# Routed expert tiles of 128 slots with adding stores, and the down products one place later in TensorE's order

## The edit

Routed tiles have 128 slots, so there are 44. The ten shared tiles all run first, and store into the output itself. A slot row carries two more values, the token's number and its weight. ScalarE multiplies a routed result by that weight, and GpSimd adds it into the output by an indirect store that adds, one after the other, with the token numbers read from the slot tile; padding slots point at spare rows. The mixing stage goes. On TensorE the order of the routed stage becomes gate/up 0, down 1, gate/up 1, down 2, transpose, gate/up 2, down 0, where down 1 and down 2 belong to the tile before that of the gate/up products. Before it was gate/up 0, down 2, gate/up 1, down 0, transpose, gate/up 2, down 1. The two last late weights are loaded at shared steps 7 and 8.

```diff
-SLOT_TILES = (TOP * ROWS + ROUTED * (FFN_TILE - 1)) // FFN_TILE
-SLOTS = SLOT_TILES * FFN_TILE
+ROUTED_TILE = 128
+SLOT_TILES = (TOP * ROWS + ROUTED * (ROUTED_TILE - 1)) // ROUTED_TILE
+SLOTS = SLOT_TILES * ROUTED_TILE
+SLOT_HALVES = ROUTED_TILE // P
+SLOT_COLS = DIM + 2
+SLOT_ID, SLOT_WEIGHT = DIM, DIM + 1
...
-SHARED_EARLY = 6
-SHARED_LATE = ROWS // FFN_TILE - SHARED_EARLY
-PHASES = (("shared", SHARED_EARLY, FFN_TILE), ("routed", SLOT_TILES, FFN_TILE),
-          ("shared", SHARED_LATE, FFN_TILE), ("shared", 1, ROWS % FFN_TILE))
-STARTS = [sum(p[1] for p in PHASES[:n]) for n in range(len(PHASES))]
-FIRST_TOKEN = [0, 0, SHARED_EARLY * FFN_TILE, (SHARED_EARLY + SHARED_LATE) * FFN_TILE]
+SHARED_TILES = -(-ROWS // FFN_TILE)
+LAST_SHARED = ROWS - (SHARED_TILES - 1) * FFN_TILE
+PHASES = (("shared", SHARED_TILES), ("routed", SLOT_TILES))
+STARTS = (0, SHARED_TILES)
 
 GATES = (0, 512, 1024)
 UPS = (256, 768, 1280)
 
-ALL_TILES = sum(p[1] for p in PHASES)
-
-LATE_AT = {2: (16, 17), 3: (18, 19), 5: (20, 21, 22, 23)}
+LATE_AT = {2: (16, 17), 3: (18, 19), 7: (20, 21), 8: (22, 23)}
...
+def width_of(phase, t):
+    if PHASES[phase][0] == "routed":
+        return ROUTED_TILE
+    return FFN_TILE if t.k < SHARED_TILES - 1 else LAST_SHARED
+
+
+FIRST_ROUTED = Tile((0, 0), STARTS[1], STARTS[1], False, True)
...
+        def store_shared(t):
+            halves = width_of(0, t) // P
+            sp.wait_ge(y_out, t.n + 1)
+            sp.dma_start(out[bass.ds(t.k * FFN_TILE, halves * P), :].rearrange("(s p) d -> p s d", p=P),
+                         yo[:, t.slot, 0:halves]).then_inc(y_stored[t.slot], 16)
+
+        def load_slots(t):
+            if t.step is None or t.step >= 1:
+                sp.wait_ge(y_out, t.n - 1)
+            if t.step is None or t.step >= 2:
+                sp.wait_ge(ids_ready, t.k - 1)
+            sp.dma_start(xg[:, t.slot, 0:SLOT_HALVES],
+                         xslot_d[bass.ds(t.k * ROUTED_TILE, ROUTED_TILE), :].rearrange("(s p) d -> p s d", p=P)
+                         ).then_inc(xg_loaded[1][t.slot], 16)
+
+        def load_first_slots(t):
+            if t.step == SHARED_TILES - 1:
+                sp.wait_ge(scattered, 16 * TOP * TILES)
+                load_slots(FIRST_ROUTED)
+
+        def load_later_slots(t):
+            if t.step != 0:
+                load_slots(t)
...
-        for phase, (kind, count, _) in enumerate(PHASES):
-            if kind == "routed":
-                sp.wait_ge(scattered, 16 * TOP * TILES)
-            early = [(0, load_late_pieces)] if phase == 0 else []
-            pipeline(sp, count, [(0, load_input(phase))] + early + [(2, store_result(phase))], STARTS[phase], phase == 0)
-            if phase == 1:
-
-                sp.wait_ge(late_ready, PIECES - LATE_FIRST)
-        for stored, count in stored_counts(y_stored, ALL_TILES):
-            sp.wait_ge(stored, count)
-        for t in range(TILES):
-            if t >= 2:
-                sp.wait_ge(half_mixed, t - 1)
-            sp.dma_start(base_t[:, t % 2], rows_of(shared_d, t)).then_inc(base_loaded[t % 2], 16)
-            if t:
-                sp.wait_ge(mixed_ready, t)
-                sp.dma_start(rows_of(out, t - 1), mixed[:, (t - 1) % 2]).then_inc(out_stored[(t - 1) % 2], 16)
-        sp.wait_ge(mixed_ready, TILES)
-        sp.dma_start(rows_of(out, TILES - 1), mixed[:, (TILES - 1) % 2]).then_inc(out_stored[(TILES - 1) % 2], 16)
-        for stored, count in stored_counts(out_stored, TILES):
+        pipeline(sp, SHARED_TILES, [(0, load_residual_pair), (0, load_late_pieces), (2, store_shared), (1, load_first_slots)],
+                 STARTS[0], True)
+        pipeline(sp, SLOT_TILES, [(0, load_later_slots)], STARTS[1], True)
+        for stored, count in stored_counts(y_stored, SHARED_TILES):
...
+        pool.wait_ge(route_loaded, 16 * 6)
+        nc.gpsimd.tensor_copy(xn_all[:, :, SLOT_ID], token_ids[:]).then_inc(token_ids_placed, 1)
+        pool.wait_ge(token_ids_placed, 1)
         pool.wait_ge(pos_ready, 1)
-        for t in range(TILES):
-            for choice in range(TOP):
+        pool.wait_ge(weight_ready, 1)
+        for choice in range(TOP):
+            if choice:
+                pool.wait_ge(scattered, 16 * TILES * choice)
+            nc.gpsimd.tensor_scalar(xn_all[:, :, SLOT_WEIGHT], weight[:, choice], 1 / (W_SCALE * H_SCALE), 1.0,
+                                    ALU.mult, ALU.mult).then_inc(weight_placed, 1)
+            pool.wait_ge(weight_placed, choice + 1)
+            for t in range(TILES):
                 pool.indirect_dma_start(xslot_d[:], bass.IndirectOffsetOnAxis(ap=pos[:, choice, t:t + 1], axis=0),
                                         xn_all[:, t], None).then_inc(scattered, 16)
 
-        pool.wait_ge(late_ready, PIECES - LATE_FIRST)
-        for stored, count in stored_counts(y_stored, STARTS[2]):
-            pool.wait_ge(stored, count)
-        for t in range(TILES):
-            if t >= 2:
-                pool.wait_ge(mixed_ready, t - 1)
-            for choice in range(TOP):
-                pool.indirect_dma_start(picked[:, t % 2, choice], None, yslot_d[:],
-                                        bass.IndirectOffsetOnAxis(ap=pos[:, choice, t:t + 1], axis=0)
-                                        ).then_inc(gathered[t % 2], 16)
+        def add_results(t):
+
+            pool.wait_ge(y_out, t.n + 1)
+            pool.wait_ge(ids_ready, t.k + 1)
+            if t.step == 0:
+                pool.wait_ge(spare_zero, 16)
+                for stored, count in stored_counts(y_stored, SHARED_TILES):
+                    pool.wait_ge(stored, count)
+            else:
+                pool.wait_ge(added, 16 * SLOT_HALVES * t.k)
+            for half in range(SLOT_HALVES):
+                pool.indirect_dma_start(out[:], bass.IndirectOffsetOnAxis(ap=ids[:, t.slot, half:half + 1], axis=0),
+                                        yo[:, t.slot, half], None, compute_op=ALU.add).then_inc(added, 16)
+
+        def slot_ids(t):
+            if t.step == 0:
+                pool.wait_ge(late_ready, PIECES - LATE_FIRST)
+            pool.wait_ge(xg_loaded[1][t.slot], 16 * (t.k_turn + 1))
+            if t.step is None or t.step >= 2:
+                pool.wait_ge(added, 16 * SLOT_HALVES * (t.k - 1))
+            nc.gpsimd.tensor_copy(ids[:, t.slot, 0:SLOT_HALVES], xg[:, t.slot, 0:SLOT_HALVES, SLOT_ID]
+                                  ).then_inc(ids_ready, 1)
+
+        pipeline(pool, SLOT_TILES, [(2, add_results), (0, slot_ids)], STARTS[1], True)
+        pool.wait_ge(added, 16 * SLOT_HALVES * SLOT_TILES)
...
         def routed_results(t):
             act.wait_ge(down_made, t.n + 1)
-            act.wait_ge(y_stored[t.slot], 16 * t.turn)
-            nc.scalar.activation(yo[:, t.slot], banks[:, 5:7, 0:DIM], ACT.Copy, scale=1 / (W_SCALE * H_SCALE)
-                                 ).then_inc(y_out, 1)
+            if t.step == 0 or t.step == 1:
+                act.wait_ge(y_stored[t.slot], 16 * SHARED_TILES // 2)
+            else:
+                act.wait_ge(added, 16 * SLOT_HALVES * (t.k - 1))
+            for half in range(SLOT_HALVES):
+                last = nc.scalar.activation(yo[:, t.slot, half], banks[:, 5 + half, 0:DIM], ACT.Identity,
+                                            scale=xg[:, t.slot, half, SLOT_WEIGHT:SLOT_WEIGHT + 1])
+            last.then_inc(y_out, 1)
...
+        pipeline(act, SHARED_TILES, stages(0, [(0, high_late_pieces)], []) + [(1, first_high_xh)], STARTS[0], True)
+        pipeline(act, SLOT_TILES, stages(1, [(2, routed_results), (0, later_high_xh)], []), STARTS[1])
...
-        def combine(t):
-
-            dve.wait_ge(gathered[t % 2], 32 * (t // 2 + 1))
-            dve.wait_ge(base_loaded[t % 2], 16 * (t // 2 + 1))
-            if t >= 2:
-                dve.wait_ge(out_stored[t % 2], 16 * (t // 2))
-            nc.vector.scalar_tensor_tensor(out=mixed[:, t % 2], in0=picked[:, t % 2, 0], scalar=weight[:, 0, t:t + 1],
-                                           in1=base_t[:, t % 2], op0=ALU.mult, op1=ALU.add).then_inc(half_mixed, 1)
-            dve.wait_ge(half_mixed, t + 1)
-            nc.vector.scalar_tensor_tensor(out=mixed[:, t % 2], in0=picked[:, t % 2, 1], scalar=weight[:, 1, t:t + 1],
-                                           in1=mixed[:, t % 2], op0=ALU.mult, op1=ALU.add).then_inc(mixed_ready, 1)
...
+        pipeline(dve, SHARED_TILES, stages(0, [(0, low_late_pieces)], [(1, finish_routing), (1, first_low_xh)],
+                                           [(2, shared_results)]), STARTS[0], True)
+        pipeline(dve, SLOT_TILES, stages(1, [(0, later_low_xh)], [], []), STARTS[1])
...
         def down(phase, q):
-            kind, _, width = PHASES[phase]
+            kind = PHASES[phase][0]
 
             def stage(t):
-                pieces = expert_pieces(phase, t) if q == 2 else current["pieces"]
+                width = width_of(phase, t)
```

(146 more changed lines are left out.)

60 lines of the change are left out of this document (36 added, 24 removed).

## The computation

```python
h = concatenate([cls_tok, tokens(x)])                      # (64, 38, 256)
h = h + attention(layernorm(h))
x = layernorm(h)
expert = lambda x, g, u, d: (silu(x @ g.T) * (x @ u.T)) @ d.T   # 256 -> 704 -> 256
probs = softmax(x @ wr.T + rb)                             # 7 routed experts
scores, idx = top_k(probs, 2); scores = scores / scores.sum()
out = expert(x, sg, su, sd)
for e in range(7):
    out = out + w[..., e:e+1] * expert(x, rg[e], ru[e], rd[e])
return h + out
```

## Where the time went without the edit

| what | us |
|---|---|
| median of three runs | 985.36 |
| lowest, highest | 985.12, 985.50 |
| span of the profiled execution | 983.5 |
| one routed tile of 256 slots (load of the slots at 708.34, the next at 720.58) | 12.24 |
| last product on TensorE ends | 923.5 |
| silu / high half on ScalarE, 128x256 | 0.383 / 0.416 |
| product on VectorE, 128x256 | 0.424 |
| scatter of one tile (GpSimd), x38 | 1.107 |
| slot load, 256 KB, from issue to landing (median) | 2.8 |
| load of a 128 KB tile of shared rows, from issue to landing (median) | 2.2 |
| gather of 128 rows in the mixing stage, from issue to landing (median) | 2.8 |

### Profiler output for the unedited kernel

One profiled execution on the slowest core, in us unless ns is written; L12 is line 12 of the kernel. 1 busy time (PEld: TensorE's weight loads), 2 busy tenths in 40 slices (PEclk: granted clock), 3 DMA queues, 4 the chain that ended last, 5 costly groups with the idle time before them and its releaser, 6 DMA issues.

```text
span 983.5 us, 18999 instructions
## 1 busy us (share of the span) xinstructions
PE 713.5 (73%) x6420; PEld 576.4 (59%) x6420; DVE 464.7 (47%) x1009; ACT 369.5 (38%) x654; POOL 120.8 (12%) x123
## 2 busy tenths in 40 slices
PE   3656664788888872348685599999999999999400
PEld 2444442567776662226564478888888888878300
DVE  4688772265555552565443334444434444434333
ACT  3465652345445442333233233333333333333100
POOL 2010111000000000000771000000000000010165
PEclk9899996778888876557798789999999999999855
DMA  5223226533333222551555101111111111111265
GB/s 157 69 95 102 90 70 220 159 90 91 91 91 90 90 87 65 174 167 38 176 189 182 43 23 44 44 43 43 43 43 43 43 43 43 43 55 44 70 183 154
DMA packets 76223, 89.17 MB, mean 91 GB/s; under 512 B 26372, under 2 KB 66220, under 8 KB 76052
## 3 DMA queue, kind: packets, MB, share of 16 engines
q1 hardware_dynamic: 70916, 72.05, 23.4%
q0 software_dynamic: 5264, 16.52, 5.1%
HBM read 53.02 MB, written 33.03 MB: 87 GB/s over the span
## 4 chain that ended last, share of the span: by engine, by line
PE 35%; DVE 18%; DMA 17%; issue 9%; ACT 8%; POOL 6%; SPq 3%; DVEq 2%; ACTq 1%; POOLq 0%
PE banks L1254 17%; PE banks L1273 7%; DMA xg<-xslot_d 6%; POOL xslot_d L525 4%; DMA attn_d<-ob 4%; PE banks L1086 3%; DMA picked<-yslot_d,pos 3%; PE banks L1158 2%; PE banks L1126 2%; SPq L376 2%; PE banks L1220 2%; ACT silu L693 2%; DVE prod L986 2%; ACT expert_w L641 1%; DVE q L837 1%
## 5 line engine op out<-in xcount | busy, mean ns | idle before, releaser
L1254 PE MATMUL banks<-xh,expert_w 128*128 128x256 f16 x1650 | 195.3, 275 | 1.5 <-DVE xh L972 1.5
L1273 PE MATMUL banks<-expert_w,hT 128*128 (+3 forms) x1242 | 160.0, 276 | 38.0 <-DVE hT L1001 37.2
L1254 PEld LDWEIGHTS banks<-xh,expert_w 128*128 x1650 | 160.8, 99 | 26.2 <-issue 7.0
L1273 PEld LDWEIGHTS banks<-expert_w,hT 128*128 128x128 f16 (+1 forms) x1242 | 118.1, 98 | 63.7 <-DVE hT L1001 38.8
L693 ACT ACTIVATE silu<-banks 128x512 f32<-128x512 f32 (+1 forms) x105 | 61.9, 590 | 173.9 <-PE banks L1254 173.8
L986 DVE SCALAR_TENSOR_TENSOR prod<-banks,silu 128x512 f32<-128x512 f32 (+1 forms) x70 | 47.8, 683 | 130.2 <-ACT silu L693 130.0
L1001 DVE TENSOR_TENSOR hT<-prod,hT 128x512 f16<-128x512 f32 (+1 forms) x105 | 71.9, 685 | 73.2 <-ACT hT L703 73.2
L1126 PE MATMUL banks<-xnT,mqk 128*128 128x304 f16 (+1 forms) x384 | 74.3, 360 | 36.6 <-DVE q L837 27.4
L703 ACT ACTIVATE hT<-prod 128x512 f16<-128x512 f32 (+1 forms) x105 | 65.5, 624 | 93.2 <-DVE prod L986 57.4
L535 POOL DMA_INDIRECT picked<-yslot_d,pos x38 | 36.9, 972 | 417.3 <-DMA yslot_d<-yo 358.6
L1086 PE MATMUL banks<-wtok,zT 128*128 128x256 f16 x342 | 45.5, 293 | 52.0 <-DVE zT L765 52.0
(11 more groups left out here) (141 smaller groups left out, 766.2 us busy)
## 6 DMA issues: line engine op xcount, KB each, us to landing
w_stage<-in_pieces SPq DMA_DIRECT2D x24, 768.0 KB, 5.7
pix<-in_patches SPq DMA_DIRECT2D x19, 384.0 KB, 3.0
xslot_d<-zero_row POOLq DMA_DIRECT2D x1, 6400.0 KB, 24.9
xg<-xslot_d SPq DMA_DIRECT2D x25, 256.0 KB, 2.8
yslot_d<-yo SPq DMA_DIRECT2D x25, 256.0 KB, 2.9
h_d<-h SPq DMA_DIRECT2D x19, 128.0 KB, 1.7
v_d<-v SPq DMA_DIRECT2D x19, 128.0 KB, 1.7
vbd<-v_d SPq DMA_DIRECT2D x64, 38.0 KB
```

The source lines that it names most:

```text
L1254: last = nc.tensor.matmul(banks[:, bank, FFN_TILE * block:FFN_TILE * block + width], pieces(d, wp, slice(cols + P * block, cols + P * bloc ...
L1273: last = nc.tensor.matmul(banks[:, 5 + half, 0:DIM], hT[0:rows, t.slot, hp, block, P * half:P * half + P], pieces(2, wp, slice(DIM * block ...
```

## Forecast, written ahead of the run

It took TensorE to bound the routed stage before, with slot-load stalls in every tile after. 985 + 121 (longer routed stage) + 57 (half clock) - 54 (mixing stage) - 24 (late weights) = 1085 us, range 1020 to 1130.

## Measured

The edit cost 15.7% of the run time.

The change made the kernel slower: 1140.57 us (1139.09 to 1142.20) against 985.34, a ratio of 1.157 with a 95% interval of 1.1555 to 1.159.

The account below looks back on a forecast made before the run.

Parts of the forecast that it names:

- the mechanism: Routed stage: the last down part of tile t-2 directly precedes tile t's transpose, so the slot load loses its cover.
- TensorE's own work: Routed stage, 128 slots: 66 gate and up products, 18 down products and two transposes take 6.1 us a tile.
- The wait: Routed stage: a 4.3 us chain to the landed slot load, 0.65 covered by the down part, stalls each tile about 3.6 us.
- The clock: Routed stage: stalls often bring half clock, costing 0 to 2 us a tile, taken as 1.3, or 57 us.
- What was given back: Outside the routed tiles: about 54 us from the mixing stage and about 24 us of idling around the late weights.
- the missing mixing stage: Kernel end: about 54 of the 60 us after the last product, in which TensorE stands still, are saved.
- the stretch around the late weights: Late weights: about 24 us of idling goes, 15 of it at 530, since ten shared tiles cover the scatter.
- The adding stores: Routed stage: each adding store takes a little over 4 us and fits in a tile.

## Afterwards

### Why the prediction was wrong

The direction and the mechanism were right, the size was not: 1085 us with a range of 1020 to 1130 was forecast, 1140.6 was measured. The step that failed is TensorE's own work in a narrow tile: 6.1 us forecast, 8.92 measured.

**Main cause.** The changed order put the last down product of a tile directly ahead of the transpose of the tile two places on, whose slot load waits for that result. TensorE then idles 2.7 us in the mean of 44 tiles, and in the routed stage its granted clock averages 0.83 instead of 1.00. With the order of before put back alone (on TensorE and, for the result copy, on ScalarE), the changed kernel took 1029.1 us instead of 1140.6; with the order kept and only the load freed from the result copy it took 1008.8 us. With tiles of 256 slots the same order cost about as much: 1060.7 us with it and 935.3 without, one run each. The second cause is the narrow tile with weights at register addresses: that kernel with the early load still takes 8.92 us a tile, and 44 x 8.92 = 392 us are 86 more than the 306 before. With fixed addresses too (every tile used the first expert, and the working out of the expert was left out), a tile took 6.08 us and the kernel 878.2 us, one run.

**The missed step: TensorE's own work.** It was summed to 6.1 us a tile from products of the last shared tile, 59 ns each. That sum is right for what it counts: 6.08 us with one fixed expert and an early load. But those products have weights at fixed addresses. A routed tile has 56 register writes of 46 ns in TensorE's queue. At 256 columns they hide under products of 109 ns, where 24 products take 2.78 us either way; at 128 columns 24 products take 1.95 us instead of 1.50 at full clock, in most tiles. The term should have been 8.92 us: 7.96 of products and 0.96 of idle time, ahead of two of the three parts for which the kernel works out the expert. This alone is 44 x 2.82 = 124 us too little.

**The wait** for the slot load was forecast at 3.6 us and measured 2.7 in the mean. From the end of the second gate and up part to the transpose it was, in the tile from 798 to 810 us of the changed kernel's trace, 3.75 us instead of 4.3: the load landed in 2.0 us instead of 2.2, and the result copy began 0.3 us after the high half had begun, not when it had ended. Of that, the down part covered 0.94 us instead of 0.65.

**The clock** was given 1.3 us a tile. Its net cost was less: 12.04 - 8.92 = 3.12 us separate the late load from the early one, 2.71 are the wait, and 0.41 is left. From the busy times (371.39 us in the 500 from 620 to 1120, so 8.95 a tile, against 7.96 with the early load) the products were slower by 0.98 us, while the idle time other than the wait fell by 0.57, from 0.96 to 0.39: a part of what the half clock cost the products took the place of idle time that the register work causes at full clock. With one expert at fixed addresses the same difference is 4.84 us (10.92 against 6.08), 128.4 / 44 = 2.9 of it idle, and 1.9 for the clock. The Trainium skill, "TensorE: Matmul & The Clock Gate", section "HAM oscillation — how this bites in real kernels", describes a loop whose DMA wait in every tile sends the clock to half each time. The trace agrees: around one such wait the granted clock was 1.00 until the load landed at 810.8 us, 0.50 between 812.80 and 813.90 and 1.00 again from 816.00 to 817.00. In the mean of the stage it was 0.83 with the late load, and 1.00 with the early one.

The three terms make 8.92 + 2.71 + 0.41 = 12.04 us, against 6.1 + 3.6 + 1.3 = 11.0. By luck two errors of about 0.9 us the other way hid part of one of 2.8; 44 x 1.04 = 46 us are the larger part of the miss of 56.

**What was given back** was close: 49.6 us by the missing mixing stage (54 forecast), as the end after the last product fell from 60 to 10.4. The routed stage grew by 530 - 306 = 224 us and the spans by 156.9, so 224 - 49.6 - 156.9 = 17.5 are left for the stretch around the late weights (24 forecast). This term is a remainder and was not measured by itself. The trace shows that the long wait of 16.4 us for late weights went, but shorter ones of 4.6 and 2.7 us appeared where the last two late weights are now loaded.

**The adding stores** fit in a tile, as forecast: one took 3.8 us from issue to landing (median), a little over 4 were forecast. Tiles of 256 slots with adding stores and the old order took 12.14 us each, and the whole kernel 935.3 us in one run, 5% less than before. So the stores and the missing mixing stage were worth having, and the gain went to the order and the narrow tile.

### What to carry to other kernels

When a product is moved in one engine's order, look for the loads that wait for its result and count the work that is left between the result and the first use of the load; a wait can open that no busy share shows. Price an instruction by a row of the same width and the same kind of address: work that is hidden under wide products, such as register writes, comes out when the products are halved. Add costs of one tile with care where one of them is idle time, since the clock and the queue's own work may hide in it.

### What the runs showed of the hardware that was not expected

A weight address from a register puts writes of 46 ns into TensorE's queue, two for every three products here. Where nothing else held TensorE, 56 of them and the arithmetic that finds the expert cost 2.84 us a tile, 51 ns for each write if all of it were theirs. Of that, 1.88 us are slower products and 0.96 idle time ahead of two of the parts that need the expert. How the 2.84 us divide between the writes and the arithmetic was not tried apart. The Trainium skill, "TensorE: Matmul & The Clock Gate", section "Back-to-back issue gap", puts a product alone at its columns over 2.4 GHz plus 2.5 ns, an estimate of 56 ns at 128 columns, and a stream of weight loads and products of 128 columns at about 81 ns. The traces here differ from the second figure where the addresses are fixed, and the measurement decides: 48 products, a new weight load before each of them, took 2.85 us in the kernel before, 59 ns each. Only with register addresses were 81 ns found. So here the weight load by itself does not cost the difference.

The half clock costs little where the queue is not limited by the array: net 0.4 us a tile with register addresses and 1.9 without, at a mean clock of 0.83 and 0.81.

Idle stretches of 2.7 to 3.1 us were enough for the half clock: in the routed stage of the changed kernel, where 42 of 44 tiles have one, the granted clock fell 43 times.
